# A decoder layer with a state-space scan: state decay, clamp and retrieval reordered among the engines

### Which function is being tuned?

```python
def step(h, inp):                                   # the scan, 8 heads of 64, state 128
    dA_t, dtx_t, B_t, C_t = inp
    h = h * dA_t[:, :, None, None] + dtx_t[..., None] * B_t[:, None, None, :]
    y = jnp.einsum('bhpn,bn->bhp', h, C_t)
    return (h, y)
...
y = jnp.moveaxis(ys, 0, 1) + D_param[None, None, :, None] * xs
y = _rmsnorm(y.reshape(Bn, Tn, D_INNER) * jax.nn.silu(z), gnorm_w)
return y @ out_w.T
```

### Which lines change?

In the scan, GpSimd decays the state of a chunk ahead of the next chunk's `make_m`, and ScalarE takes the exponential ahead of the squares. VectorE, not ScalarE, clamps chunks 0 and 1; the products of the memory's weights go to other banks, and TensorE starts its first chunk on an earlier wait. In the retrieval the two tiles of a pair keep their attention weights, and the memory its values, on rows 0 to 49 and 64 to 113, so that the two matmuls of a pair stand on two halves of the array's rows; the shift by the row's maximum moves from a VectorE subtraction into the bias of ScalarE's exponential. The first normalized pair is turned, and the first tile's queries are made, among the last pairs. What is left out of the diff is event names, wait counts, banks, and the old places of moved functions.

```diff
--- before.py
+++ after.py
@@ -267,6 +267,9 @@
 
         place[0] = qT_at
         qT = cut([3, NG, P])
+
+        def Q_BANK(t):
+            return bank[5] if t == 0 else bank[7]
...
@@ -488,15 +491,15 @@
 
             pool.wait_ge(pool_once, at("state_set"))
             make_m(0, 0)
+            make_m(1, 1)
             pool.wait_ge(dve_once, at("first_cleared_2"))
-
-            def step(t, p, first=False):
-
+            decay_state(0)
+
+            def step(t, p):
+
+                decay_state(t)
                 make_m(t + 1, 1 - p)
-                decay_state(t)
-                if not first:
-                    sum_squares(t - 1, 1 - p)
-            step(0, 0, True)
+                sum_squares(t - 1, 1 - p)
             step(1, 1)
             with pool.Fori(1, NT // 2 - 1) as i:
...
@@ -687,17 +690,16 @@
                 act.wait_ge(pe_once, at("nat_turned"))
                 act.activation(w_nat[0:SD, :, :].rearrange("p a n -> p (a n)"), in_bank("n", 0)[0:SD, :], ACT.Copy).then_inc(act_once, reached("nat_kept"))
 
-            def clamp(t, p, wait):
+            def clamp(t, p):
                 act.wait_ge(S(f"cum_loaded{p}"), 8 * (t - p) + 16)
-                if wait:
-                    act.wait_ge(S("intra_mm"), t - 1)
+                act.wait_ge(S("intra_mm"), t - 1)
                 for h in range(H):
                     i = act.activation(lmat[:, p, h, :], cum_all[:, p, h, :], ACT.Relu, bias=cum[:, ds(t * H + h, 1)], scale=-1.0)
                 i.then_inc(S("clamped"), 1)
 
-            def decay_matrix(t, p):
+            def decay_matrix(t, p, sign=-1.0):
                 act.wait_ge(S("clamped"), t + 1)
-                act.activation(lmat[:, p, :, :], lmat[:, p, :, :], ACT.Exp, scale=-1.0).then_inc(S("decay_mat"), 1)
+                act.activation(lmat[:, p, :, :], lmat[:, p, :, :], ACT.Exp, scale=sign).then_inc(S("decay_mat"), 1)
 
             row_sd(1, range(0, 4))
             act.wait_ge(S("w_loaded"), 32)
...
@@ -721,22 +723,19 @@
                     soft_plus()
                 if kind == "n":
                     keep_nat()
-                    act.wait_ge(dve_once, at("cum_kept"))
-                    act.wait_ge(S("conv_sum"), NX * (NBLK - 1))
-                    act.wait_ge(S("past_kept"), NX * (NBLK // 2))
-                    clamp(0, 0, False)
                 if (kind, n) == ("z", NZ * NBLK - 3):
                     silu_conv(PAIRS * NBLK - 2)
             silu_conv(PAIRS * NBLK - 1)
+            act.wait_ge(dve_once, at("wend_diff"))
+            act.activation(ecum_rows, cum_rows, ACT.Exp).then_inc(act_once, reached("ecum_exp"))
             act.wait_ge(pe_once, at("w_sk_mm"))
             act.activation(w_sk[0:SD, :], bank[7][0:SD, 0:D], ACT.Copy).then_inc(act_once, reached("w_sk_kept"))
             act.wait_ge(pe_once, at("w_valT_mm"))
             act.activation(w_valT.rearrange("p k n -> p (k n)"), bank[5][:, :], ACT.Copy).then_inc(act_once, reached("w_valT_kept"))
-            decay_matrix(0, 0)
-            act.wait_ge(dve_once, at("wend_diff"))
+            decay_matrix(0, 0, 1.0)
             act.activation(wend, wend, ACT.Exp).then_inc(act_once, reached("wend_exp"))
             act.activation(dec, dec, ACT.Exp).then_inc(act_once, reached("dec_exp"))
-            act.activation(ecum_rows, cum_rows, ACT.Exp).then_inc(act_once, reached("ecum_exp"))
+
             def square(t, p):
                 act.wait_ge(S("gated_ready"), t + 1)
                 act.activation(sq[:, p, :, :], gated[:, p, :, :], ACT.Square).then_inc(S("sq_ready"), 1)
...
@@ -755,20 +754,19 @@
                                bias=nrm[:, 2, i], scale=nrm[:, 1, i]).then_inc(S("res_added"), 1)
 
             act.wait_ge(pe_once, at("w_key_mm"))
-            act.activation(w_key.rearrange("p k n -> p (k n)"), bank[6][:, :], ACT.Copy).then_inc(act_once, reached("w_key_kept"))
+            act.activation(w_key.rearrange("p k n -> p (k n)"), bank[3][:, :], ACT.Copy).then_inc(act_once, reached("w_key_kept"))
+            decay_matrix(1, 1, 1.0)
             act.wait_ge(pe_once, at("w_vgate_mm"))
-            act.activation(w_vgate.rearrange("p k n -> p (k n)"), bank[4][:, :], ACT.Copy).then_inc(act_once, reached("w_vgate_kept"))
+            act.activation(w_vgate.rearrange("p k n -> p (k n)"), bank[2][:, :], ACT.Copy).then_inc(act_once, reached("w_vgate_kept"))
             act.wait_ge(pe_once, at("w_val_mm"))
             act.activation(w_val.rearrange("p k n -> p (k n)"), bank[7][:, :], ACT.Copy).then_inc(act_once, reached("w_val_kept"))
-            clamp(1, 1, False)
-            decay_matrix(1, 1)
             act.wait_ge(S("res_cols"), 4)
 
             def act_step(t, p, first=False):
 
-                clamp(t + 1, 1 - p, True)
+                clamp(t + 1, 1 - p)
+                decay_matrix(t + 1, 1 - p)
                 square(t - 1, 1 - p)
-                decay_matrix(t + 1, 1 - p)
                 scale_rows(t - 1)
                 keep_out(t - 1, first)
             act_step(1, 1, True)
...
@@ -836,8 +834,9 @@
                 act.wait_ge(S("val_mm"), b + 1)
                 act.wait_ge(S("mean_ready"), b + 1)
                 for j in range(2):
-                    i = act.activation(vals[0:POOL, b, j * D:(j + 1) * D], bank[VAL_BANK[b]][0:POOL, j * D:(j + 1) * D], ACT.Identity,
-                                       scale=mean_s[0:POOL, b, j:j + 1])
+                    for r in (slice(0, POOL), slice(HP, HP + POOL)):
+                        i = act.activation(vals[r, b, j * D:(j + 1) * D], bank[VAL_BANK[b]][r, j * D:(j + 1) * D], ACT.Identity,
+                                           scale=mean_s[r, b, j:j + 1])
                 i.then_inc(S("vals_ready"), 1)
 
             act.wait_ge(pe_once, at("bias_turned"))
...
@@ -860,16 +859,17 @@
             keep_rows(1)
 
             def exp_logits(n):
-                act.wait_ge(S("logit_shifted"), n + 1)
-                act.activation(logit[:, n % 2, :], logit[:, n % 2, :], ACT.Exp).then_inc(S("logit_exp"), 1)
+                act.wait_ge(S("logit_min"), n + 1)
+                for i in range(2):
+                    lv = logit[:, n % 2, i * POOL:(i + 1) * POOL]
+                    m = act.activation(lv, lv, ACT.Exp, bias=red[:, 0, i:i + 1], scale=-1.0)
+                m.then_inc(S("logit_exp"), 1)
 
             def keep_attnT(n):
                 act.wait_ge(S("attn_turned"), n + 1)
                 if n >= 2:
                     act.wait_ge(S("gate_mm"), n - 1)
-                x0 = 2 * (n % 3)
-                act.activation(attnT[0:POOL, n % 2, :].rearrange("p (i n) -> p i n", i=2), banks[0:POOL, x0:x0 + 2, 320:320 + P], ACT.Copy
-                               ).then_inc(S("attnT_ready"), 1)
+                act.activation(attnT[0:HP + POOL, n % 2, 0:P], bank[2 * (n % 3)][0:HP + POOL, 320:320 + P], ACT.Copy).then_inc(S("attnT_ready"), 1)
 
             def tanh_gates(n):
                 act.wait_ge(S("gate_mm"), n + 1)
...
             exp_logits(0)
             keep_pool(1)
             keep_sides(1)
             for n in range(NT // 2):
                 if n:
                     tanh_gates(n - 1)
+                keep_attnT(n)
+                if n + 1 < NT // 2:
+                    exp_logits(n + 1)
                 if n == 5:
                     row_sd2(0)
-                if n >= 6:
-                    norm_pair(n - 6)
-                keep_attnT(n)
-                if n >= 6:
-                    keep_pair(n - 6)
-                if n + 1 < NT // 2:
-                    exp_logits(n + 1)
-            tanh_gates(NT // 2 - 1)
-
-            def keep_q_rows(t):
-                act.wait_ge(S("q_rows_mm"), t + 1)
-                if t:
-                    act.wait_ge(S("q_mm"), t)
-                act.activation(q_rows.rearrange("p (h c) -> p h c", c=32)[:, :, 0:HD], bank[7][:, 0:D].rearrange("p (h d) -> p h d", d=HD), ACT.Copy
-                               ).then_inc(S("q_rows_ready"), 1)
-
...
@@ -951,11 +951,16 @@
                 act.activation(oT, bank[6][:, :], ACT.Copy).then_inc(S("oT_ready"), 1)
 
             act.wait_ge(S("pads_zero"), 6)
-            for t in range(2):
-                keep_q_rows(t)
-                keep_q(t)
+            keep_q_rows(0)
+            norm_pair(1)
+            tanh_gates(NT // 2 - 1)
+            keep_q(0)
+            keep_pair(1)
+            keep_q_rows(1)
+            keep_q(1)
             norm_tile(4)
             row_sd2(1)
+            act.activation(nrm[:, 5, 0:1], eps_col[:, :], ACT.Exp)
             def keep_tokens(t):
...
@@ -1130,11 +1135,20 @@
             for a in range(2):
                 r = slice(a * HP, (a + 1) * HP)
                 dve.tensor_copy(d_cols[r, :], d_skip[r, :].rearrange("p (k a) -> p k a", a=2)[:, :, a]).then_inc(dve_once, reached(f"d_cols_set_{a + 1}"))
-            dve.wait_ge(S("conv_done"), NX * NBLK)
-
-            def finish_decays():
+            dve.wait_ge(S("conv_sum"), NX * NBLK)
+
+            def clamp(t):
```

(163 more changed lines are left out.)

### Where does the old version spend its time?

The page is one execution under the profiler, slowest core; times in us unless marked ns, Lnnn a source line. Parts: engine busy times, 40 slices in busy tenths (PEclk is TensorE's granted clock), DMA queues, the critical chain, the costliest instruction groups (busy, mean ns, idle before and its releaser), DMA issues.

```text
span 681.0 us, 14066 instructions
## 1 busy us (share of the span) xinstructions
PE 612.4 (90%) x4826; PEld 484.0 (71%) x4827; DVE 386.7 (57%) x945; ACT 326.3 (48%) x709; POOL 170.9 (25%) x190
## 2 busy tenths in 40 slices
PE   7999977878877899998789999998779999999995
PEld 5444446656655756565478888887679999999994
DVE  4977746776666667275445555564454544444431
ACT  3888976666556441225366665555113332322310
POOL 0200014555666330552000000000021223223211
PEclk9999968899889898997699999999779999999998
DMA  8000305444442292000700000000830101101100
GB/s 252 29 0 0 105 4 181 148 132 131 131 139 73 77 399 94 4 0 2 246 10 17 12 16 18 18 17 18 243 114 17 41 31 31 43 25 38 34 16 0
DMA packets 47275, 49.50 MB, mean 73 GB/s; under 512 B 7606, under 2 KB 41626, under 8 KB 47226
## 3 DMA queue, kind: packets, MB, share of 16 engines
q1 hardware_dynamic: 41882, 43.65, 19.7%
q0 software_dynamic: 2208, 5.14, 2.7%
q10 hardware_dynamic: 3136, 0.07, 0.3%
HBM read 39.24 MB, written 5.26 MB: 65 GB/s over the span
## 4 chain that ended last, share of the span: by engine, by line
PE 70%; issue 10%; DVE 9%; ACT 4%; POOL 4%; DVEq 1%; DMA 1%; POOLq 0%; ACTq 0%
PE banks L2152 12%; PE banks L2163 12%; PE banks L1635 10%; PE banks L2008 4%; DVE arena L1179 3%; PE banks L1914 3%; PE banks L2033 2%; PE banks L1669 2%; POOL arena L480 2%; PE banks L1984 2%; PE banks L2038 2%; PE banks L2051 2%; PE banks L2047 2%; DVE ybuf L1394 1%; PE banks L1952 1%
## 5 line engine op out<-in xcount | busy, mean ns | idle before, releaser
L2163 PE MATMUL banks<-arena,prob_b 128*128 x368 | 83.1, 379 | 0.0
L996 ACT ACTIVATE prob_b<-banks,gate_w 128x128 f32<-128x128 f32 x92 | 26.2, 368 | 117.5 <-PE banks L2152 117.5
L2152 PE MATMUL banks<-ybuf 128*128 128x128 f32 x560 | 78.7, 275 | 0.0
L2163 PEld LDWEIGHTS banks<-arena,prob_b 128*128 128x128 f32 x368 | 68.2, 190 | 8.4
L2152 PEld LDWEIGHTS banks<-ybuf 128*128 128x128 f32 x560 | 72.1, 192 | 1.1
L1635 PE MATMUL banks<-featT,ybuf 128*128 128x512 f32 x160 | 70.2, 594 | 1.1 <-ACT featT L647 1.1
L1394 DVE TENSOR_REDUCE ybuf<-banks 128x12 f32<-128x1848 f32 (+1 forms) x32 | 46.2, 1442 | 21.2 <-PE banks L2008 21.2
L1635 PEld LDWEIGHTS banks<-featT,ybuf 128*128 128x128 f32 x160 | 29.8, 190 | 36.6 <-issue 35.0
L1115 DVE SCALAR_TENSOR_TENSOR arena<-arena,conv_w 128x512 f32<-128x512 f32 x72 | 48.9, 746 | 11.5 <-ACT arena L661 11.5
L611 POOL DMA_INDIRECT out<-featT,dts x23 | 23.3, 1013 | 121.5 <-DVE featT L1581 121.5
L471 POOL TENSOR_TENSOR arena<-arena 128x1024 f32<-128x1024 f32 x16 | 37.7, 2358 | 57.7 <-ACT arena L700 57.7
(11 more groups left out here) (347 smaller groups left out, 1275.6 us busy)
## 6 DMA issues: line engine op xcount, KB each, us to landing
arena<-cum_rows SPq DMA_DIRECT2D x16, 512.0 KB, 4.7
arena<-W1T SPq DMA_DIRECT2D x8, 1024.0 KB, 13.3
arena<-W2T SPq DMA_DIRECT2D x8, 1024.0 KB, 11.1
arena<-arena SPq DMA_DIRECT2D x16, 320.0 KB, 3.2
featT<-ecum_rows SPq DMA_DIRECT2D x30, 128.0 KB, 3.0
xres<-x SPq DMA_DIRECT2D x4, 512.0 KB, 10.8
x_rows<-xres SPq DMA_DIRECT2D x16, 128.0 KB, 2.3
ybuf<-attn_in_wT SPq DMA_DIRECT2D x1, 1288.0 KB, 7.1
```

Source lines behind the costliest of these rows:

```text
L996: i = act.activation(hidT[:, p, f, :], bank[2 * p + 1][:, (f - 4) * P:(f - 3) * P], ACT.Relu, bias=b1_cols[:, ds(e * NFF + f, 1)])
L2152: m = pe.matmul(bank[2 * p + half][:, f * P:(f + 1) * P], w1_now[k][p][:, (4 * half + f) * P:(4 * half + f + 1) * P], xsT[:, p, k, :], sta ...
L2163: m = pe.matmul(bank[4 + p][:, 0:D], hidT[:, p, f, :], w2_of[:, ds(e * NFF + f, 1), :].rearrange("p a n -> p (a n)"), start=(f == 0), stop ...
```

### How fast was the old version?

| | |
|---|---|
| time, median of 3 runs | 683.0 us (681.26 to 684.34) |
| the profiled execution's own time | 682.72 us |
| its span | 681.0 us |
| its mean granted TensorE clock | 0.947 |

### Faster or slower?

Change in run time: -5.1%.

The changed kernel takes 647.69 us (median of 4 runs, 644.36 to 649.93) against 682.13 us before in the same comparison: a ratio of 0.949, 95% interval 0.944 to 0.954. It is 5% faster, and the profiled execution has a span of 645.4 us at a mean granted clock of 0.965.

The account below looks back on a forecast made before the run. The prediction took a ring of waits to bound the scan, with TensorE setting the pace once it shrank. Savings of 21 us (scan), 6 (start) and 9.5 (retrieval and queries) sum to 36.5, so 646 us, range 635 to 661.

Parts of the forecast that it names:

- the ring of waits: Scan: decay waits for make_m, make_m for ScalarE's exponential, that for the square after the last state addition; 8.04 us per decay.
- The start: Ahead of the first state addition: two clamps leave ScalarE's queue and TensorE starts earlier; 6 us saved of 18.2.
- the step that failed: Scan after the change: TensorE, the busiest engine, sets the pace at 6.7 us a chunk, taken as 6.5; VectorE 5.5.
- The rival: Scan: lower clock granted throughout, TensorE about 11 us a chunk, 14 intervals lose some 3 each; about 710 us; slower 0.03.
- The retrieval: Retrieval and queries: faster pairs and earlier queries, less the cost of doubled value matmuls and copies; net 9.5 us saved.
- the 0.9 saved of the forecast: Retrieval pairs: array halves working at once halve the four matmuls' 1.96 us; 0.9 saved on each of seven pairs, 6 us.
- The queries moved among the pairs: Between last tanh and first score: queries made among the last pairs take some 5 of 6.6 us off the path.
- The doubled value matmuls: Retrieval: doubling the value matmuls and their copies was forecast to cost about 1.5 us.
- (scan): Scan, additions of chunks 0 to 14: 1.5 us saved on each of 14 intervals, 21 us.

### Why was the prediction right in its sum, and wrong in what paces the scan?

**The main cause.** The kernel went from 682.1 to 647.7 us because the ring of waits in the state-space scan was broken. Between the state additions of chunks 0 and 14, 111.6 us became 89.5: 22.1 us, 1.58 a chunk. With both old orders put back in the changed kernel (GpSimd's decay behind `make_m`, ScalarE's exponential behind the square) the chunk was at 7.97 us again, exactly as before, and the kernel took 667.7 us. The start of the scan gave 7.6 us more, the retrieval and the queries some 5.5.

**The ring.** The prediction said that the decay waits for `make_m`, that one for the exponential, that one for the square of rows gated after the last addition. This was right: VectorE stood idle 2.17 us a chunk for the decay before, and not at all in the changed kernel's steady chunks.

**Which edit breaks it.** The prediction treated the two reorderings as one; ahead of the experiments GpSimd's was taken for the main one. The chunk takes 7.97 us with neither, 6.83 with ScalarE's alone, 7.30 with GpSimd's alone and 6.39 with both. ScalarE's order is worth 1.14 us alone, GpSimd's 0.67, and together 1.58, less than their sum. They do different things. ScalarE's alone leaves a ring, but a shorter one: the decay still waits for `make_m`, which waits for VectorE's masked product, 6.88 us in the steady chunks. GpSimd's alone takes the decay out of the ring, but then VectorE is full with operations that GpSimd's work stretches, 7.5 us in the steady chunks. In whole times: 667.7, 650.3, 658.9 and 647.7 us. ScalarE's alone brings the kernel within the uncertainty of the full change, although its scan ends 5.9 us later: 2.9 of these came back behind the scan, where the changed kernel was granted a clock of 0.92 and that one 0.97.

**The pace afterwards: the step that failed.** The prediction had TensorE pace the new scan, at 13.41 us of work in two chunks at a clock of 0.89, 6.7 us each, taken as 6.5. The measured 6.39 us came close for another reason, which is luck. With half of TensorE's output projection left out (its busy time 0.7 us less a chunk), the chunk stayed at 6.39. It is VectorE that is full, 15.1 to 15.3 of 16 us, and it waits for no other engine in the steady chunks. Its own work, read as 5.5 us a chunk from the trace before, comes to about 5.8 with the short gaps between its operations (the shortest intervals of its loop are 5.76), and the rest is time in which its operations run long. The prediction put this overlap at nothing.

**Why they run long.** A gate of four operations takes 1.13 us when GpSimd stands clear of it, 1.33 us when one short sum of squares (0.49 us) begins beside it, and 3.02 us when the end of `make_m`, both sums of squares and the decay stand on it, as with ScalarE's old order. A gated-rows operation takes 0.69 us alone and 1.57 us when the decay has started 0.02 us ahead of it. Where the gated rows were first by less than 0.01 us, they kept 0.69 and the decay took 1.59 in place of 1.04. With the decay cut to 8 columns of 512, no gated-rows operation took over 0.73 us and the chunk fell to 6.13 us; the gates stayed as long as they were. In these traces only operations that read SBUF alone are stretched; those with an input in PSUM keep 0.68 us beside `make_m`. The Trainium skill, "SBUF — State Buffer", section "SBUF: two separate sides", says that VectorE and GpSimd share a pair of ports that is locked whole by whichever comes first, where VectorE's operation has two inputs in SBUF or runs in a two-port mode. By that rule the operation that comes second waits until the first has ended: the traces agree, as the gated rows that started at 122.33 ended at 123.90, 0.55 us behind the decay that began at 122.31 and took 1.04, and as it was the decay that grew where the gated rows came first. The short sum of squares fits too: beside it the gate's second operation takes 0.55 us in place of 0.35 and ends 0.15 us behind it, and that is the step from 1.13 to 1.33. Both ends come 0.15 to 0.2 us sooner than the operation's own time behind GpSimd's end would give, and GpSimd's spans in a profile are rough.

**The clock.** The mean clock of the scan rose from 0.92 to 1.00 as TensorE's idle time ahead of the state matmuls shrank from 2.1 us to 0.74. The share of TensorE's busy time does not tell the two apart: with half the projection left out it was busy 71.3 of 89.4 us, 80% as in the kernel before (89.5 of 111.6), idle for 0.5 to 1.1 us ahead of the state matmuls of a steady chunk, and granted 1.00. The rival, a denser scan granted the lower clock, did not come about. Its price was also low by its own terms: 6.7 us at 0.89 make 11.9 us at half the clock, not 11, so 14 intervals lose 3.9 us each and the sum is about 720 us, not 710. At 1.00 TensorE is busy 14.5 of 16 us, 5.8 a chunk and not 6.7, which is also why it does not set the pace. Some of the gain is given back directly behind: between the last addition and the first tanh the clock is 0.92, where it was 0.97. The last projection and the fillers, 1.99 and 2.79 us before, took 2.78 and 4.64 there, 2.6 us more.

**The start.** 6 us were forecast, 7.6 measured. The two clamps, 2.44 us each, left ScalarE's queue, and the first transpose of the scan came at 88.02 in place of 91.20. That is 3.2 us. The other 4.4 us lie between it and the first addition, and the prediction had no term for what the rows show there, a changed clock: before, TensorE stood idle for 4.4 us ahead of the transpose and was then granted its lower level of 1.2 GHz (0.50) from 91.2 to 97.6; after, the wait was 1.3 us and the clock 1.00. The matmuls of one product of the memory's weights took 2.07 us before and 1.13 after. Clamps, earlier wait, banks and the new filler matmuls among those products (1.60 us) were not tried one by one, so their shares stay open. VectorE's clamp of chunk 1 took 3.75 us and that of chunk 0 1.88: seven of its eight operations took 0.28 us, and the last, which began beside GpSimd's `make_m`, 2.38 and ended 0.08 us behind it. This clamp lies on the chain of waits.

**The retrieval.** Here the term was mis-sized: 9.5 us were forecast. With the start and scan alone changed the kernel took 653.2 us, so this part is worth 5.5, and 5.8 by the stages of the two traces. The halves of the array do work at once: four matmuls took 1.09 us in place of 1.96, and a pair 4.15 in place of 5.0, close to the 0.9 saved of the forecast. The Trainium skill, "TensorEngine Tiling (Array Packing)", section "Key Properties", states that different tiles of the array operate independently and can load weights and multiply in parallel; the trace agrees for two tiles of rows. But only five of the seven intervals gained. The one that holds two loads of ScalarE's function tables (1.28 us each) took 5.41 us, 0.4 more than before, and the last, with the first queries in it, 6.64, 0.15 more; the clock was at its lower level of 1.2 GHz in that one before and after. So 6 us became 3.8. The queries moved among the pairs gave 4.3 of 5 us. Ahead of the first pair the cost was 3.2, not 1.5 us. The doubled value matmuls cost nothing (1.89 us of the chain in place of 1.87), but their copies on ScalarE took 1.92 us in place of 0.84, and the logits' matmuls behind them, at a clock down to 0.50, 3.76 in place of 2.26. That is 2.6 us for the doubling. The 2.6 us of the projection and the fillers at the lower clock come on top, though no edit of the retrieval stands ahead of them, and shorter stages between the two give some of it back.

The terms missed by 1.1 us (scan) and 1.6 (start) on one side and by 3.7 (retrieval) on the other. They cancel in part, so 646 us against 647.7 is luckier than its terms.

### What carries over to other kernels?

When a ring of waits through several engines sets the pace, list every engine's order in it, and ask what each edit leaves behind: here one left a shorter ring (6.83 us a chunk), the other no ring but a full engine whose operations collide (7.30). The gains do not add (1.14 and 0.67 alone, 1.58 together), so try each alone. Once it is broken, take the fullest engine's durations from the trace as bounds from below, because work that ran alone in the idle time of the ring will now overlap; ask for every GpSimd operation that meets a VectorE operation with both inputs in SBUF. An order that leaves GpSimd's work in VectorE's idle time or beside its PSUM reads can be better than one that removes a wait. And compare the ends of the stage that was changed as well as whole times: a clock granted lower behind it hid 2.9 of 5.9 us here.

### What did the runs show of the hardware that I had not expected?

- VectorE's operations that read SBUF alone wait beside GpSimd: a gate of 1.13 us took 3.02, one operation of 0.69 us 1.57; GpSimd's decay itself took up to 1.59 in place of 1.04 when VectorE had started first. A clamp of eight operations took 1.88 us clear of `make_m` and 3.75 when the last of them began beside it: that one took 2.38 us, the others 0.28.
- Operations with one input in PSUM kept their 0.68 us beside GpSimd's `make_m`.
- A TensorE with shorter idle stretches was granted more clock: 1.00 in the scan where it stood idle for 0.2 to 1.1 us ahead of the state matmuls of a steady chunk (6.13 to 7.30 us a chunk), 0.92 to 0.94 where it mostly stood idle for 2.1 us (7.97 us a chunk). Its busy share was 80% in one scan of each kind.
